# A fused two-layer language tower on one core: counts shared otherwise, weights prepared later, a product of the rank loop on POOL, attention rows read back in parts, the last statistics and the normalisation divided

## The chip, the core and the metric

The kernel runs on one core of a Trainium2 chip. The core has five instruction streams: PE (TensorE, the matrix engine, whose weight loads are listed apart as PEld), DVE (VectorE), ACT (ScalarE), POOL (GpSimd) and SP (SyncE, which here only issues transfers). Each works through its own instructions in order and waits for the others by semaphores; sixteen DMA engines carry the transfers. The metric is the device time of one launch in microseconds, less is better; the median of several runs is compared.

## The reference

The input is 64 sequences of 256 token ids below 68. Each is embedded in 128 columns and goes through two layers. Cut to its steps (layernorms and residuals are written out once):

```python
h = embed_weight[x]                                   # 64 x 256 x 128
p = layernorm(h)
h = h + softmax(tanh((p @ Wa) @ p.T)) @ p             # per sequence
r = layernorm(h)                                      # experts: the best 2 of 8
gate_vals, idx = top_k(r @ router_w, 2)
for e in range(8):
    y = layernorm(r + relu(r @ w1[e] + b1[e]) @ w2[e] + b2[e]) * gamma[e] + beta[e]
    out += sum(where(idx == e, softmax(gate_vals), 0)) * y
h = h + out
h = h + ssd_mixer(layernorm(h))                       # convolution, gated state-space scan, per sequence
m = layernorm(h)                                      # no residual, two triangular products per row
h = h + gelu(m @ tril(W1).T + b1) @ tril(W2).T + b2
```

## The kernel before, in words

Up to the experts no position matters: two positions of a sequence with the same token id have the same row. So attention and experts work on 64 x 68 = 4352 rows, one for each sequence and token id, with the number of times that the id occurs as a weight. The program goes through these stages, one behind the other:

- Token loop, counts (0 to 37.8 us in the profile). PE spreads two sequences' ids over 68 partitions, DVE compares them with the partition's number (`onehot`, L1204). ACT sums the one-hots of the first `2 * COUNT_DVE` = 40 sequences (L993), DVE reduces those of the other 24 at once (L1207); ACT weights the embedding with the counts (L1000). At token step 23 PE transposes weight matrices of later stages into banks, and DVE copies them out (L1213 to L1227) ahead of attention.
- Attention (to 94.5). Four sequences a pass: PE's numerators (L702), products on DVE (L1237, L1251) and POOL (L514, L516), transposes, and router logits in a bank (`logits_of`, L692), which DVE copies at L1259.
- Routing (to 110.9). DVE finds the two best experts of each row and the table `tile_ei`, which says for each of `NX` = 41 tiles of 256 rows which expert it belongs to.
- Rank loop (to 138.6). The list of rows of each tile, `slot_row`, is made by matmuls: in each of 17 passes DVE compares low parts of the places (`lo_hot`, L1311, 512 columns), high parts (`hi_hot`, L1313, 4 x 82 = 328 columns), and multiplies the latter with the row numbers (`hi_row`, L1316); PE sums the products of the two in bank 4.
- Expert stage (to about 300). For each tile SP loads its expert's two weight matrices into a ring of four buffers (`expert_weights`, L406: `up_w` 128 x 1028, `down_w` 128 x 896 float32); POOL gathers its rows by indirect transfers (L524 and around); PE, ACT and DVE compute it. SP reads all attention rows back (`hrows`, L420) in one transfer, at tile 3.
- Combine (to 402), then the sequence stage (to 1035): one sequence a step in a loop of many phases on all engines; each ends with `h3` (L1518) and its bn_stats (L1480) in `h3_bns`.
- Statistics (to 1044): DVE turns the bn_stats of all `NCH` = 128 row blocks into means and variances (L1526 to L1533), ACT takes the root (L1162), DVE the inverse (L1536).
- Triangular stage (to 1131): 32 steps of `TD` = 4 blocks. DVE normalises four blocks into `xn` (L1544), PE transposes them (L960), ACT copies (L1169), PE multiplies (L966), ACT applies gelu (L1173), PE multiplies (L972), DVE adds (L1552) the sum of residual and bias that POOL made (L642), SP stores.

`rolling(engine, body, n, ...)` writes a loop as a software pipeline: the first and last steps are unrolled, the middle is a hardware loop of four steps; `valid(lag)` says whether the phase that lags so many steps is there. `wait_past(engine, name, k)` waits until step k's count of a semaphore, if there is such a step.

## Time and profile before

| | before |
| --- | --- |
| three runs | 1131.87, 1132.24, 1134.05 us (median 1132.24) |
| the profiled execution | 1136.05 us, span 1134.3 |
| mean granted clock of TensorE | 0.943 of 2.4 GHz |
| PE busy | 960.1 us (85%) |
| PE weight loads | 840.8 (74%) |
| DVE | 966.2 (85%) |
| POOL | 842.3 (74%) |
| ACT | 656.7 (58%) |
| DMA packets | 95.31 MB, mean 84 GB/s |

Rows of three views stand below. A row of busy time by stretch has the stretch (start:end, us), its length, then the busy time of PE, PEld, DVE, ACT and POOL with the number of their instructions, the granted clock of TensorE as a share of full speed, the busy share of the DMA engines, and GB/s. A row of the timeline has the start, the time (from the start of the first to the end of the last when several of a kind are joined, "x8"), the engine, the line, the operation, its output and input, and in brackets how long the engine had been idle and what ended that. A row of the groups by line has the number of instructions, then the busy time of all and the mean of one in ns, then the idle time ahead of them.

### The profile page before, as it was taken

Reading aid. Unit: us, or ns where it says so; the run is one execution under the profiler, and the core shown is the slowest. Engines: PE = TensorE matmul, PEld = TensorE weight load, DVE = VectorE, ACT = ScalarE, POOL = GpSimd, SP = SyncE. Lnnn points to the kernel's source line nnn. Section 1 sums busy time; section 2 is a strip of 40 time slices with the busy share of each in tenths; the row PEclk is TensorE's granted clock in tenths of the full one; section 3 lists DMA queues with packets and bytes.
Section 4 is the critical chain, followed back from the end, with each engine's and each line's share of the span. In section 5 each row is a group of like instructions: output and inputs, shape, how many; then the busy total and the mean of one; then the engine's idle time right before and its main releaser. Section 6 shows DMA issues by size and latency. Waiting matters only on the chain. (4 is left out here: it accounts for less than half of the span.)

```text
span 1134.3 us, 27379 instructions
## 1 busy us (share of the span) xinstructions
PE 960.1 (85%) x6319; PEld 840.8 (74%) x6319; DVE 966.2 (85%) x2670; ACT 656.7 (58%) x1886; POOL 842.3 (74%) x1179
## 2 busy tenths in 40 slices
PE   7593679999713259999999999999999999995897
PEld 4153569999612248899999999999999999984665
DVE  7987837777667769999999999999999999996997
ACT  6451045555312246777777777777777777773443
POOL 5471067777377728999999999999999999994453
PEclk9999999999955559999999999999999999996999
DMA  8121098999534410000000000000000000000333
GB/s 229 37 86 41 3 346 324 333 342 327 211 100 127 130 48 22 19 20 18 18 16 18 18 18 18 18 19 17 19 18 18 18 18 18 18 15 1 93 94 109
DMA packets 85745, 95.31 MB, mean 84 GB/s; under 512 B 9346, under 2 KB 70700, under 8 KB 85708
## 3 DMA queue, kind: packets, MB, share of 16 engines
q1 hardware_dynamic: 80908, 85.05, 23.0%
q0 software_dynamic: 4800, 9.84, 3.4%
q8 instruction: 14, 0.23, 0.1%
q14 instruction: 23, 0.19, 0.0%
HBM read 25.37 MB, written 24.90 MB: 44 GB/s over the span
## 5 line engine op out<-in xcount | busy, mean ns | idle before, releaser
L1465 DVE SCALAR_TENSOR_TENSOR late<-bank,tap_col,late 128x255 f32<-128x255 f32 (+2 forms) x384 | 154.9, 473 | 0.0
L521 POOL DMA_INDIRECT early<-xd,slot_row x82 | 79.4, 968 | 69.5 <-DVE slot_row L1319 50.6
L1455 DVE SCALAR_TENSOR_TENSOR late<-bank,tap_col,late 128x255 f32<-128x255 f32 (+2 forms) x192 | 92.2, 480 | 9.4 <-ACT late L1109 4.8
L521 POOL DMA_INDIRECT early<-yd,pos_u x68 | 64.7, 951 | 30.4 <-issue 15.5
L600 POOL TENSOR_TENSOR late<-late 128x512 f32<-128x512 f32 x64 | 81.6, 1275 | 6.5 <-DVE late L1510 3.5
L747 PE MATMUL bank<-down_w,early 128*128 128x128 f32 x656 | 79.7, 275 | 0.0
L642 POOL TENSOR_TENSOR late<-arena,trib_bc 128x512 f32<-128x512 f32 x32 | 42.2, 1322 | 50.4 <-DVE late L1552 47.6
L1029 ACT ACTIVATE early<-bank,up_w 128x256 f32<-128x256 f32 x164 | 68.7, 473 | 17.8 <-PE bank L737 17.8
L772 PE MATMUL bank<-ident,early 128*128 128x128 f32 x34 | 15.2, 448 | 72.5 <-ACT xT L1052 54.6
L747 PEld LDWEIGHTS bank<-down_w,early 128*128 128x128 f32 x656 | 76.5, 192 | 0.0
L612 POOL TENSOR_TENSOR late<-late 128x512 f32<-128x512 f32 x64 | 66.7, 1043 | 8.0 <-DVE late L1432 5.1
L1101 ACT ACTIVATE late<-bank,bias_col,tap_col 128x256 f32<-128x256 f32 x64 | 36.1, 565 | 63.0 <-PE bank L903 62.8
L944 PE MATMUL bank<-win_T,late 128*128 128x256 f32 x256 | 71.9, 404 | 0.0
L737 PE MATMUL bank<-x_hi,up_w 128*128 128x256 f32 x328 | 70.5, 298 | 0.9 <-DMA up_w<-arena 0.8
L1020 ACT CAST x_hi<-bank 128x256 fp32r<-128x256 f32 x41 | 15.3, 373 | 96.0 <-PE bank L757 96.0
L856 PEld LDWEIGHTS bank<-late 128*128 128x128 f32 x512 | 68.1, 194 | 3.5
L593 POOL TENSOR_SCALAR_AFFINE_SELECT late<-late 128x1024 f32<-128x1024 f32 x64 | 70.0, 1093 | 0.5 <-ACT late L1086 0.5
L895 PE MATMUL bank<-wout_T,late 128*128 128x128 f32 x512 | 68.6, 278 | 0.6 <-ACT late L1071 0.6
L903 PE MATMUL bank<-late,win_T 128*128 128x256 f32 x256 | 66.9, 385 | 0.5 <-ACT late L1149 0.5
L566 POOL TENSOR_TENSOR late<-late,d_bc 128x512 f32<-128x512 f32 x64 | 66.8, 1044 | 0.0
L814 PE MATMUL bank<-late 128*128 128x64 f32 x512 | 64.8, 270 | 0.1
L856 PE MATMUL bank<-late 128*128 128x64 f32 x512 | 64.9, 271 | 0.0
(293 smaller groups left out, 3401.0 us busy)
## 6 DMA issues: line engine op xcount, KB each, us to landing
up_w<-arena SPq DMA_DIRECT2D x41, 514.0 KB
down_w<-arena SPq DMA_DIRECT2D x41, 448.0 KB, 4.5
out<-late SPq DMA_DIRECT2D x32, 256.0 KB, 2.3
rows_r<-sd SPq DMA_DIRECT2D x64, 102.0 KB
yd<-early SPq DMA_DIRECT2D x41, 128.0 KB, 4.0
sd<-up_w SPq DMA_DIRECT2D x34, 128.0 KB
late<-late SPq DMA_DIRECT2D x64, 64.0 KB, 1.9
hd<-down_w SPq DMA_DIRECT2D x16, 136.0 KB
```

What stands on the lines that cost most here:

```text
L521: g.indirect_dma_start(out=dst, out_offset=None, in_=src, in_offset=bass.IndirectOffsetOnAxis(ap=rows, axis=0)).then_inc(S[sem], 16)
L593: g.affine_select(out=decay[:, s], in_=decay[:, s], compare_op=ALU.is_ge, fill=0.0, base=0, pattern=[[0, CH], [0, H], [1, P]], channel_mul ...
L600: g.tensor_tensor(gated, y[:, s], zs[:, s], ALU.mult).then_inc(S["k_gt"], 1)
L737: last = mm(u[:, f * N2:(f + 1) * N2], up_w[:, s, w + ft * P:w + (ft + 1) * P], rows[:, s % 2, :], start=(n == 0), stop=(n == 2))
L747: last = mm(bank[4 + s % 2][:, j * D:(j + 1) * D], hid[:, s % 2, ft, j * P:(j + 1) * P], down_w[:, s, ft * D:(ft + 1) * D], start=(ft == 0 ...
L856: last = mm(Y[:, 0 * DI + h * HD:0 * DI + (h + 1) * HD], decay[:, s, 0, h, :], xdt[:, 0, h * HD:(h + 1) * HD], start=True, stop=True)
L895: last = mm(OUT[:, c * D:(c + 1) * D], gT[:, n, c * P:(c + 1) * P], wout_T[:, n, :], start=(n == 0), stop=(n == 1))
L903: last = mm(P_X[:, c * T:(c + 1) * T], win_T[:, DI + c * P:DI + (c + 1) * P], xpos[:, s, :], start=True, stop=True)
L944: last = mm(Z[:, c * DI:(c + 1) * DI], xpos[:, s, c * P:(c + 1) * P], win_T[:, 0:DI], start=True, stop=True)
L1029: last = a.activation(hid[:, s % 2, ft, :], bank[2 * (s % 2) + hb][:, f * N2:(f + 1) * N2], ACT.Relu, bias=up_w[:, s, 2 * F + ft:2 * F + f ...
L1455: v.scalar_tensor_tensor(out=acc[:, s, 2, j:T], in0=P_BC[:, 0:T - j], scalar=tap_col[:, 2, TAPS - 1 - j:TAPS - j], in1=acc[:, s, 2, j:T], ...
L1465: v.scalar_tensor_tensor(out=acc[:, s, n, j:T], in0=P_X[:, n * T:(n + 1) * T - j], scalar=tap_col[:, n, TAPS - 1 - j:TAPS - j], in1=acc[:, ...
```

## The change

Six edits. (1) ACT sums 56 sequences' one-hots and DVE 8 (`COUNT_DVE` 28). PE's weight transposes come after the token loop, and DVE's copies of them after attention. The router logits lie in bank 4, and the logits of the last groups come up to two passes earlier. (2) In the rank loop POOL makes the product with the row numbers; DVE only compares, and PE waits for both. (3) SP starts the loop of expert weights when the tile table is there (`x_tile`) and waits for the row list (`x_slot`) at tile 3; `hi_row` lies in the fourth weight buffer instead of the first. (4) The attention rows are read back in six parts, at six tiles. SP's expert loop is unrolled. (5) The statistics of the first 62 sequences (124 blocks) are taken ahead of the last sequence's output; those of the last two come within the triangular stage's first steps, their root by a power on POOL. (6) Of the four normalisations of a step DVE makes two, ACT two (`m_xa`), as x times inverse plus bias; ACT calls gelu once on a dummy ahead of the stage.

```diff
-        hi_row = up_w[:, 0, 0:HOT * NSL].rearrange("p (q w) -> p q w", w=NSL)
+        hi_row = up_w[:, 3, 0:HOT * NSL].rearrange("p (q w) -> p q w", w=NSL)
...
-        COUNT_DVE = B // 2 - 12
+        COUNT_DVE = B // 2 - 4
...
+            H_LOADS = (10, 14, 18, 22, 26, 30)
+
             def expert_weights(m, r, k):
-                e = sp.value_load(tile_ei[0:1, bass.ds(k, 1)], min_val=0, max_val=E - 1)
+                e = sp.value_load(tile_ei[0:1, k:k + 1], min_val=0, max_val=E - 1)
...
             def expert_sp(m, r, valid):
                 k = 4 * m + r
+                if isinstance(m, int) and k == 3:
+                    sp.wait_ge(S["x_slot"], 1)
                 if valid(0):
                     expert_weights(m, r, k)
-                if isinstance(m, int) and k == 3:
-                    for q in range(4):
-                        sp.wait_ge(S[f"row_st{q}"], ROWS_BEFORE[q])
-                    sp.dma_start(hrows, hd.rearrange("(n p) d -> p n d", p=P)).then_inc(S["ld_h"], 16)
+                if k in H_LOADS:
+                    a, b = (NTILE * (H_LOADS.index(k) + x) // len(H_LOADS) for x in range(2))
+                    sp.dma_start(hrows[:, a:b, :], hd.rearrange("(n p) d -> p n d", p=P)[:, a:b, :]).then_inc(S["ld_h"], 16)
...
-            sp.wait_ge(S["x_slot"], 1)
+            sp.wait_ge(S["x_tile"], 1)
...
-            rolling(sp, expert_sp, NX, 4, 4)
+            for k in range(NX + 4):
+                expert_sp(k // 4, k % 4, lambda lag: lag <= k < NX + lag)
...
+            for c in range(NTILE // 2):
+                o, n = 4 * (c % 2), 2 * c
+                pool.wait_ge(S["x_hit"], c + 1)
+                wait_past(pool, "x_hotu", c - 1)
+                g.tensor_tensor(hi_row[:, o:o + 4, :].rearrange("p (s n) w -> p s n w", s=TOPK), hi_hot[:, o:o + 4, :].rearrange("p (s n) w -> p s n w", s=TOPK),
+                                row_id[:, n:n + 2].unsqueeze(1).unsqueeze(3).to_broadcast([P, TOPK, 2, NSL]), ALU.mult).then_inc(S["x_hotp"], 1)
...
             def mlp_pool(m, r, valid):
                 k = 4 * m + r
+                if isinstance(k, int) and k == 2:
+                    pool.wait_ge(S["f_tail"], 1)
+                    g.tensor_tensor(h3_s[:, 3, NCH - 2 * CH:NCH], h3_s[:, 2, NCH - 2 * CH:NCH], half_pow[:, :].to_broadcast([P, 2 * CH]),
+                                    ALU.pow).then_inc(S["f_sdm"], 1)
                 if valid(0):
...
+                    pool.wait_ge(S["f_nb"], 1)
...
-                if n == 23:
-                    pe.wait_ge(S["ld_rout"], 16 * N_ROUT)
...
+            pe.wait_ge(S["ld_rout"], 16 * N_ROUT)
+            for c in range(4):
+                last = t.transpose(bank[0][:, c * P:(c + 1) * P], win_rows[:, c, :], ident[:, :])
...
-            for k in range(B // GA + 5):
+            for k in range(B // GA + 3):
...
-                if k >= 5:
-                    if k == 5:
-                        pe.wait_ge(S["w_trc"], 3)
-                    logits_of(k - 5)
...
+                if k == 5:
+                    pe.wait_ge(S["e_rden"], 1)
+                last_ones = {B // GA: (k - 5, k - 4), B // GA + 1: (k - 4,), B // GA + 2: (k - 4, k - 3)}
+                for n in last_ones.get(k, (k - 5,)):
+                    if n >= 0:
+                        logits_of(n)
...
             for c in range(NTILE * TOPK // 4):
                 pe.wait_ge(S["x_hot"], c + 1)
+                pe.wait_ge(S["x_hotp"], c + 1)
...
+                    pe.wait_ge(S["m_xa"], k)
...
-            a.activation(h3_s[:, 3, :], h3_s[:, 2, :], ACT.Sqrt, bias=eps_ln[:, :], scale=1.0 / D).then_inc(S["f_sdm"], 1)
+            a.activation(h3_s[:, 3, 0:NCH - 2 * CH], h3_s[:, 2, 0:NCH - 2 * CH], ACT.Sqrt, bias=eps_ln[:, :], scale=1.0 / D).then_inc(S["f_sdm"], 1)
+            a.activation(stat[:, 12:13], eps_ln[:, :], ACT.Gelu)
             def mlp_act(m, r, valid):
                 k = 4 * m + r
+                if valid(0):
+                    act.wait_ge(S["f_nb"], 1 if isinstance(k, int) else 2)
+                    wait_past(act, "m_xt", k - 1)
+                    for c in range(TD // 2, TD):
+                        n = TD * k + c
+                        last = a.activation(xn[:, r % 2, c, :], h3[:, bass.ds(n * P, P)], ACT.Identity, bias=h3_s[:, 1, bass.ds(n, 1)],
+                                            scale=h3_s[:, 4, bass.ds(n, 1)])
+                    last.then_inc(S["m_xa"], 1)
...
-            dve.wait_ge(S["w_tr"], 1)
-            v.tensor_scalar(win_T[:, 0:DI], bank[0][:, 0:DI], 0.5, None, ALU.mult)
...
+            dve.wait_ge(S["w_tr"], 1)
+            v.tensor_scalar(win_T[:, 0:DI], bank[0][:, 0:DI], 0.5, None, ALU.mult)
...
-            v.tensor_copy(tile_ei[:, :], tile_e)
+            v.tensor_copy(tile_ei[:, :], tile_e).then_inc(S["x_tile"], 1)
...
+                wait_past(dve, "x_hotp", c - 1)
+                v.tensor_tensor(four(hi_hot[:, o:o + 4, :]), count_hi.unsqueeze(1).unsqueeze(1).to_broadcast([P, TOPK, 2, NSL]),
+                                wide(pos[:, :, 1, n:n + 2], NSL), ALU.is_equal).then_inc(S["x_hit"], 1)
                 wait_past(dve, "x_hotu", c - 1)
...
-                dve.wait_ge(S["x_hit"], c + 1)
-                v.tensor_tensor(four(hi_row[:, o:o + 4, :], None), four(hi_hot[:, o:o + 4, :], None),
-                                row_id[:, n:n + 2].unsqueeze(1).unsqueeze(3).to_broadcast([P, TOPK, 2, NSL]), ALU.mult).then_inc(S["x_hot"], 1)
+                v.tensor_tensor(four(lo_hot[c % 2]), count_lo.unsqueeze(1).unsqueeze(1).to_broadcast([P, TOPK, 2, P]),
+                                wide(pos[:, :, 2, n:n + 2], P), ALU.is_equal).then_inc(S["x_hot"], 1)
...
+            def spread(a, b):
+
+                dve.wait_ge(S["k_bn"], b // CH)
...
+            def inverse(a, b):
+
+                part = slice(a, b)
+                link(v.reciprocal(h3_s[:, 4, part], h3_s[:, 3, part]))
+                v.scalar_tensor_tensor(out=h3_s[:, 1, part], in0=h3_s[:, 0, part], scalar=-1.0, in1=h3_s[:, 4, part],
+                                       op0=ALU.mult, op1=ALU.mult).then_inc(S["f_nb"], 1)
...
+                if isinstance(k, int) and k == B + 2:
+                    spread(0, NCH - 2 * CH)
                 if valid(3):
...
-            dve.wait_ge(S["k_bn"], B)
-            col = [h3_bns[:, :, c] for c in range(6)]
...
             dve.wait_ge(S["f_sdm"], 1)
-            link(v.reciprocal(h3_s[:, 4, :], h3_s[:, 3, :]))
+            inverse(0, NCH - 2 * CH)
...
-                    for c in range(TD):
+                    for c in range(TD // 2):
...
+                if isinstance(k, int) and k == 3:
+                    dve.wait_ge(S["f_sdm"], 2)
+                    inverse(NCH - 2 * CH, NCH)
+                if isinstance(k, int) and k == 1:
+                    spread(NCH - 2 * CH, NCH)
+                    dve.wait_ge(S["f_st"], 2)
+                    v.tensor_scalar(h3_s[:, 2, NCH - 2 * CH:NCH], h3_s[:, 2, NCH - 2 * CH:NCH], 1.0 / D, EPS_LN, ALU.mult, ALU.add).then_inc(S["f_tail"], 1)
```

The rank loop on DVE before, from its first pass on; `x_hi` and `x_lo` are the two `lo_hot` buffers, `early` as output is `hi_hot`, `up_w` is `hi_row`:

```order
L1311 TENSOR_TENSOR x_hi<-early 128x512 [waits dchain]
L1313 TENSOR_TENSOR early<-early 128x328
L1316 TENSOR_TENSOR up_w<-early 128x328 [waits x_hit]
L1311 TENSOR_TENSOR x_lo<-early 128x512
L1313 TENSOR_TENSOR early<-early 128x328
L1316 TENSOR_TENSOR up_w<-early 128x328 [waits x_hit]
L1311 TENSOR_TENSOR x_hi<-early 128x512 [waits x_hotu]
```

DVE at the same place after the change:

```order
L1342 TENSOR_TENSOR early<-early 128x328 [waits dchain]
L1345 TENSOR_TENSOR x_hi<-early 128x512
L1342 TENSOR_TENSOR early<-early 128x328
L1345 TENSOR_TENSOR x_lo<-early 128x512
L1342 TENSOR_TENSOR early<-early 128x328 [waits x_hotp]
L1345 TENSOR_TENSOR x_hi<-early 128x512 [waits x_hotu]
```

The product is gone from DVE (it stands 17 times on POOL, behind `x_hit`), the two compares have changed places, and from the third pass on the narrow one waits for POOL's product of an earlier pass (`x_hotp`).

DVE at the end of the sequence stage after the change (before, the six statistics stood behind the very last bn_stats, 128 blocks wide):

```order
L1529 BN_STATS h_bns<-arena 128x6 [waits k_fin]
L1529 BN_STATS h_bns<-arena 128x6
L1459 TENSOR_TENSOR late<-h_bns 128x124 [waits k_bn]
L1460 TENSOR_TENSOR late<-h_bns 128x124
L1461 TENSOR_TENSOR late<-h_bns 128x124
L1462 TENSOR_SCALAR late<-late 128x124 [waits dchain]
L1463 TENSOR_TENSOR late<-late 128x124
L1464 SCALAR_TENSOR_TENSOR late<-late 128x124 [waits dchain]
L1561 RECIPROCAL late<-late 128x2 [waits k_fin,k_pw]
L1569 SCALAR_TENSOR_TENSOR arena<-bank,late 128x128 [waits k_hgc,k_out,k_rs]
L1569 SCALAR_TENSOR_TENSOR arena<-bank,late 128x128
```

The six statistics over 124 blocks now stand ahead of the last sequence's reciprocal and output pair.

ACT in the hardware loop of the triangular stage before, two steps:

```order
L1167 REGISTER_ALU
L1169 COPY late<-bank 128x512 [waits m_1,m_xt]
L1173 ACTIVATE late<-bank,trib_col 128x512 [waits m_2,m_1]
L1167 REGISTER_ALU
L1169 COPY late<-bank 128x512 [waits m_1,m_xt]
L1173 ACTIVATE late<-bank,trib_col 128x512 [waits m_2,m_1]
```

ACT in the same loop after, one step (ISA rows set registers of addresses):

```order
L1191 ISA [waits m_xt,f_nb]
L1191 ISA
L1191 ACTIVATE late<-arena,late 128x128
L1191 ISA x2
L1191 ACTIVATE late<-arena,late 128x128
L1198 COPY late<-bank 128x512 [waits m_1,m_xt]
L1202 ACTIVATE late<-bank,trib_col 128x512 [waits m_2,m_1]
```

Two normalisations now stand ahead of each copy, behind a wait for PE's transposes of an earlier step (`m_xt`) and the inverse (`f_nb`).

## Rows read from the trace of the kernel before

**Rows 1.** Busy time by stretch: the expert and the triangular stages
```profile
138.60:300.00 161.40, 143.94 (x1186) 138.67 (x1187) 107.72 (x422) 86.45 (x240) 108.85 (x122) 1.00 0.91 328
...
1053.00:1125.40 72.40, 65.00 (x378) 47.01 (x378) 71.97 (x137) 34.36 (x54) 35.54 (x27) 1.00 0.35 99
```

**Rows 2.** Timeline: token loop, counts, and the start of attention
```profile
24.67 0.40 ACT L993 ACTIVATE early<-onehot 68x256 f32<-68x256 uint8 x1
...
25.83 5.35 DVE L1204 TENSOR_SCALAR onehot<-bank,vocab 68x512 uint8<-68x512 f32 x8 [1.62 <-PE bank L668]
...
31.21 6.55 DVE L1207 TENSOR_REDUCE counts<-onehot 68x24 f32<-68x6144 uint8 x1
37.80 2.44 ACT L1000 ACTIVATE xT<-xT,counts 68x128 f32<-68x128 f32 x8 [12.63 <-DVE counts L1207]
...
39.13 5.39 PE L702 MATMUL bank<-xT 68*68 68x512 f32 x6 [0.81 <-ACT xT L1000]
...
40.95 0.18 DVE L1227 COPY arena<-bank 128x32 f32<-128x32 f32 x1
```

**Rows 3.** Timeline: end of the attention loop
```profile
91.36 3.10 PE L695 MATMUL bank<-router_sb,hT 128*128 128x8 f32 x14
...
94.49 0.44 DVE L1259 COPY early<-bank 128x272 f32<-128x272 f32 x1 [4.19 <-PE bank L695]
```

**Rows 4.** Timeline: rank loop on DVE, second and last passes
```profile
112.00 0.50 DVE L1316 TENSOR_TENSOR up_w<-early 128x328 fp32r<-128x328 f32 x1
112.42 0.69 DVE L1311 TENSOR_TENSOR x_lo<-early 128x512 fp32r<-128x512 f32 x1
...
136.74 0.50 DVE L1316 TENSOR_TENSOR up_w<-early 128x328 fp32r<-128x328 f32 x1
```

**Rows 5.** Timeline: products on POOL and DVE in the attention loop
```profile
58.40 1.03 POOL L514 TENSOR_TENSOR early<-down_w 68x512 f32<-68x512 f32 x1 [0.76 <-DVE down_w L1237]
58.90 1.08 DVE L1251 TENSOR_TENSOR early<-down_w,xT 68x512 f32<-68x512 f32 x1
...
59.40 1.48 POOL L516 TENSOR_TENSOR down_w<-down_w,stat 68x512 f32<-68x512 f32 x1
...
89.62 0.69 DVE L1251 TENSOR_TENSOR early<-down_w,xT 68x512 f32<-68x512 f32 x1
```

**Rows 6.** Groups by line, 500 to 900 us: a narrower product on POOL
```profile
L618 POOL TENSOR_TENSOR late<-late 128x256 f32<-128x256 f32 x42 | 25.9, 616 | 5.6
```

**Rows 7.** Timeline: statistics between the sequence and triangular stages
```profile
1034.50 0.61 DVE L1518 SCALAR_TENSOR_TENSOR arena<-bank,late 128x128 f32<-128x128 f32 x2 [1.86 <-PE bank L895]
...
1035.25 5.37 POOL L642 TENSOR_TENSOR late<-arena,trib_bc 128x512 f32<-128x512 f32 x4 [2.81 <-DVE arena L1518]
...
1036.68 1.45 DVE L1529 TENSOR_TENSOR late<-h_bns 128x128 f32<-128x128 f32 x1
...
1040.63 0.28 DVE L1532 TENSOR_TENSOR late<-late 128x128 f32<-128x128 f32 x1
...
1041.27 0.40 ACT L1162 ACTIVATE late<-late,eps_ln 128x128 f32<-128x128 f32 x1 [6.84 <-DVE late L1533]
1041.70 0.95 DVE L1536 RECIPROCAL late<-late 128x128 f32<-128x128 f32 x1 [0.47 <-ACT late L1162]
...
1043.95 2.05 PE L960 MATMUL bank<-ident,late 128*128 128x128 f32 x8 [9.54 <-DVE late L1544]
...
1046.64 1.28 ACT L1173 ACT_TABLE_LOAD   x1
```

**Rows 8.** Timeline: last steps of the triangular stage
```profile
1123.30 2.06 DVE L1544 TENSOR_SCALAR late<-arena,late 128x128 f32 x4
...
1125.41 0.66 PE L960 MATMUL bank<-ident,late 128*128 128x128 f32 x4 [0.17 <-DVE late L1544]
...
1125.91 1.02 PE L966 MATMUL bank<-late,tri_T 128*128 128x512 f32 x2
...
1126.77 1.05 PE L972 MATMUL bank<-tri_T,late 128*128 128x128 f32 x8
```

More of the change, by code:

```diff
@@ L694, in logits_of @@
                 for n in range(k * GA * V // P, (k + 1) * GA * V // P):
-                    last = mm(bank[0][:, n * E:(n + 1) * E], hT[:, n * P:(n + 1) * P], router_sb[:, :], start=True, stop=True)
+                    last = mm(bank[4][:, n * E:(n + 1) * E], hT[:, n * P:(n + 1) * P], router_sb[:, :], start=True, stop=True)
                 last.then_inc(S["r_lg"], 1)
-            for k in range(B // GA + 5):
+            for k in range(B // GA + 3):
                 if k < B // GA:
@@ L1251, in _ @@
                     v.tensor_tensor(xrows[:, q], crows[:, (k - 2) % 3], rstd_h[:, q, :].unsqueeze(2).to_broadcast([V, GA, D]), ALU.mult).then_inc(S["at_x"], 1)
+            dve.wait_ge(S["w_tr"], 1)
+            v.tensor_scalar(win_T[:, 0:DI], bank[0][:, 0:DI], 0.5, None, ALU.mult)
+            v.tensor_copy(win_T[:, DI:BANK], bank[0][:, DI:BANK]).then_inc(S["w_trc"], 1)
+            dve.wait_ge(S["w_tr"], 2)
+            v.tensor_copy(win_T[:, BANK:NZX], bank[1][:, 0:P])
+            v.tensor_copy(windt_T[:, :], bank[1][:, P:P + H])
+            link(v.tensor_copy(normw_col[:, :], bank[1][:, P + H:P + H + DI // P]))
+            v.tensor_scalar(tap_col[:, :, :], tap_col[:, :, :], 0.5, None, ALU.mult)
+            v.tensor_scalar(bias_col[:, :], bias_col[:, :], 0.5, None, ALU.mult)
+            for c in range(DI // P):
+                last = v.tensor_scalar(wout_T[:, c, :], bank[1][:, (2 + c) * P - 64:(3 + c) * P - 64], normw_col[:, c:c + 1], None, ALU.mult)
+            last.then_inc(S["w_trc"], 1)
+            dve.wait_ge(S["w_tr"], 3)
+            v.tensor_tensor(tri1_T[:, :], bank[2][:, 0:P], upper[:, :], ALU.mult)
+            v.tensor_tensor(tri2_T[:, :], bank[2][:, P:2 * P], upper[:, :], ALU.mult)
+            v.tensor_copy(up_t[:, :, 2 * F:W12], bank[2][:, 2 * P:2 * P + E * FT].rearrange("p (e c) -> p e c", e=E)).then_inc(S["w_trc"], 1)
             def each(ap):
@@ L1258, in _ @@
             dve.wait_ge(S["w1_cut"], 2)
-            link(v.tensor_copy(logits[:, :, :].rearrange("p n e -> p (n e)"), bank[0][:, 0:NTILE * E]))
+            link(v.tensor_copy(logits[:, :, :].rearrange("p n e -> p (n e)"), bank[4][:, 0:NTILE * E]))
             for s in range(TOPK):
@@ L1379, in combine_dve @@
                     v.bn_stats(g_bns[:, s, :], h2[:, r, :]).then_inc(S["n_bn"], 1)
-                    dve.wait_ge(S["ld_h"], 16)
+                    dve.wait_ge(S["ld_h"], 16 * 6)
                     dve.wait_ge(S["n_bn"], NX + k + 1)
@@ L1423, in _ @@
             P_X, P_BC, Z, SEG, Y, TURN, SC, OUT = bank
+            def spread(a, b):
+                dve.wait_ge(S["k_bn"], b // CH)
+                part = slice(a, b)
+                col = [h3_bns[:, part, c] for c in range(6)]
+                v.tensor_tensor(h3_s[:, 0, part], col[1], col[4], ALU.add)
+                v.tensor_tensor(h3_s[:, 1, part], col[1], col[4], ALU.subtract)
+                link(v.tensor_tensor(h3_s[:, 2, part], col[2], col[5], ALU.add))
+                v.tensor_scalar(h3_s[:, 0, part], h3_s[:, 0, part], 0.5, None, ALU.mult)
+                link(v.tensor_tensor(h3_s[:, 3, part], h3_s[:, 1, part], h3_s[:, 1, part], ALU.mult))
+                v.scalar_tensor_tensor(out=h3_s[:, 2, part], in0=h3_s[:, 3, part], scalar=D / 4.0, in1=h3_s[:, 2, part],
+                                       op0=ALU.mult, op1=ALU.add).then_inc(S["f_st"], 1)
+            def inverse(a, b):
+                part = slice(a, b)
+                link(v.reciprocal(h3_s[:, 4, part], h3_s[:, 3, part]))
+                v.scalar_tensor_tensor(out=h3_s[:, 1, part], in0=h3_s[:, 0, part], scalar=-1.0, in1=h3_s[:, 4, part],
+                                       op0=ALU.mult, op1=ALU.mult).then_inc(S["f_nb"], 1)
             def step(m, r, valid):
```

62 lines of the change are left out of this document (19 added, 43 removed).

## The prediction

> **What bounds the kernel now.** I read the busy time by stretch first, then the timeline where two stretches meet, and the groups by line for prices. No engine bounds the whole span. In the expert stage the DMA engines are busy 0.91 of 161.40 us and move 328 GB/s, PE is next with 143.94 us; in the triangular stage DVE is busy 71.97 of 72.40 us with PE at 65.00, ACT at 34.36 and POOL at 35.54 [rows 1]. Two ACT instructions a step and 54 of them make 27 steps: 2.68 us a step. Ahead of attention ACT waits 12.63 us for DVE's count reduction [rows 2]; at the end of attention DVE waits 4.19 us for PE's logits [rows 3]. In the rank loop DVE runs without a gap: 16 passes lie between 112.00 and 136.74, 1.546 us each [rows 4]. Between the last sequence and the first transposes of the triangular stage PE stands idle 9.54 us behind DVE [rows 7]. The sequence stage, more than half of the span, is not touched, so only these five places can give or take time.
>
> **Counts.** ACT's last of 40 counts starts at 24.67 and takes 0.40; 16 more end at 25.07 + 16 x 0.40 = 31.5. DVE's reduction over 24 sequences took 6.55 us, over 8 it takes a third, 2.2. It starts when the one-hots end (31.21 now), and DVE stood still 1.62 us ahead of the last ones because PE did the weight transposes in the middle of its token loop; these now come after the loop, beneath the reduction. So 31.21 - 1.62 + 2.2 = 31.8, where ACT's first weighting started at 37.80 [rows 2]: **-6.0** (-4.4 if the pause stays, -6.3 if ACT's counts alone end it).
>
> **Weight copies.** DVE's copies end at 40.95 + 0.18 = 41.13, beside the first half of PE's numerators, which start at 39.13 and need 5.39/6 x 2 = 1.8 us [rows 2]: the numerators end within 0.2 us of them, so taking the copies away gains nothing there. They now stand where DVE waits 4.19 us for the logits [rows 3]; the stretch from 39.13 to 41.13 bounds them by 2.0 us. **0**; without that cover they would cost 2.0.
>
> **Last logits.** Two sequence groups' logits are issued earlier, about 4 of the last 14 matmuls, 3.10/14 = 0.22 each [rows 3]: **-0.9** (0 to -1).
>
> **Rank loop.** The product with the row number, L1316, goes from DVE to POOL. On DVE it holds 0.50 us and the next instruction starts 0.42 after it, so DVE alone would need 1.546 - 0.42 = 1.126 a pass [rows 4]. On POOL a product of 512 columns takes 1.03 [rows 5] and one of 256 takes 0.616 [rows 6]; 328 columns lie between, 0.74. If the two engines ran freely beside each other, DVE's 1.126 would be the pass: 17 x -0.42 = -7.1. But a row says that they don't: DVE's L1251 takes 0.69 alone and 1.08 when it is issued 0.50 us into a POOL product, and the POOL product issued during it then takes 1.48 instead of 1.03. The three together last from 58.40 to 60.88, 2.48 us, against 1.03 + 0.69 + 1.03 = 2.75 one behind the other [rows 5]: they run in turns, and 0.27/2 = 0.13 us is hidden at each handover. A pass has POOL's product and two DVE products with two handovers: 0.74 + 1.126 - 0.26 = 1.61, 17 x 0.06 = **+1.1**. Fully one behind the other with nothing hidden it is 0.74 + 0.50 + 0.69 = 1.93, +6.5. PE's rank matmuls wait one semaphore more, but they are behind DVE already.
>
> The Trainium skill, SBUF — State Buffer, section "Who interferes with whom", says that a VectorE instruction with two SBUF inputs contends with a GpSimd instruction that reads SBUF, and that the one that comes second blocks for the whole instruction. The stretched products of [rows 5] agree with the contention; by the rule's wording the handover hides nothing, and the edit meant to unload DVE would cost what rival B below gives.
>
> **Expert weights.** SP now waits for the tile table alone, and loads the weights of tiles 0, 1 and 2 while the rank loop runs (the factors of the rank matmul moved from the first to the fourth buffer for this). A tile is 128 x (1028 + 896) x 4 B = 0.985 MB, three are 2.96 MB. At the stage's 328 GB/s that is 9.0 us, at 328/0.91 = 360 it is 8.2 [rows 1]. As the stage is a stream of DMA bytes, what is moved ahead of it comes off its end, in a stretch where the queues have nothing else to do: **-8.5**. The lower bound is what is won when PE paces: 3 steps x (161.40 - 143.94)/41 = -1.3. Reading the attention rows back in six parts moves the same bytes; as they no longer stand as one block ahead of a tile's weights this is smoother, and I count 0. SP's unrolled loop issues the same transfers.
>
> **Statistics.** Now the first transposes start at 1043.95, 8.84 us after DVE's last output pair L1518 ends (1034.50 + 0.61). DVE's statistics stand in between, and slowly: POOL's four residual sums L642 run from 1035.25 for 5.37 us, and DVE's L1529 takes 1.45 beside them where L1532, as wide, takes 0.28 behind them [rows 7]. After the change the statistics of 62 sequences stand ahead of the last L1518, where DVE waits 1.86 us for PE and POOL has no sum to do (L642 waits for the inverse now): six instructions at 0.28 are 1.7 us, which fits. Behind L1518 stay the last bn_stats (0.9, an estimate out of the 1.57 us up to L1529), the reciprocal 0.95, a product 0.28, and half of the first normalisation, (1043.95 - 1042.65)/2 = 0.65: 2.8 in all, **-6.0**. The two last sequences' statistics come back in steps 1 and 3 as nine narrow instructions of about 0.14, half of L1532: **+1.3**. Together -4.7; if the early ones run at 1.45 they overflow the wait by 3 to 4 us, and -1 is left; -6 if the tail hides.
>
> **Gelu's table.** ACT loaded it, 1.28 us, ahead of the first gelu at 1046.64 [rows 7]; it is now loaded by a dummy right behind the square root, where ACT is idle. **-1.0** (0 to -1.28, as the pipeline's fill covers some).
>
> **Normalisation shared.** DVE keeps two of four instructions, 2.06/2 = 1.03 us less a step [rows 8], so 2.68 - 1.03 = 1.65: it no longer bounds. ACT takes two activations of 128 columns, 0.40 at most each by the square root [rows 7], on top of 34.36/27 = 1.27 [rows 1]: 2.07. PE needs 0.50 for the transposes (1125.41 to 1125.91), 0.86 for the first product (to 1126.77) and 0.89 to 1.05 for the second [rows 8]: 2.25 to 2.41, I take 2.32, and PE is the bound. With about 28 of the 32 steps outside fill and drain: 28 x (2.68 - 2.32) = **-10.1** (at most 28 x 0.43 = -12.0). POOL's sums stay at 35.54/27 = 1.32 a step [rows 1], below all of these.
>
> Sum: -6.0 + 0 - 0.9 + 1.1 - 8.5 - 4.7 - 1.0 - 10.1 = -30.1. The profiled execution took 1136.05 (span 1134.3), 3.8 above the median 1132.24; from 1136.05 the sum leads to 1105.95, so against the median I forecast 1102.1.
>
> **The rivals.** A, POOL's product runs free beside DVE: the rank loop gives -7.1 instead of +1.1, 1093.9. For it: DVE's compares write more than they read, their inputs being broadcast columns. Against: [rows 5]. B, whole-instruction exclusion: +6.5, 1107.5; for it the 1.08 us row, against it the 2.48 us that the three took. C, the triangular stage goes on needing PE's present 65.00/27 = 2.41 a step [rows 1] and the 0.17 us in which PE waits for a normalisation [rows 8], now of two engines: 2.58 a step, 28 x 0.10 = -2.8, 1109.4. D, the expert stage is paced by PE (0.89 of it busy), and the early loads give only -1.3: 1109.3.
>
> Slower is one mechanism: ACT, whose order is normalise, copy, gelu, becomes a serial chain with PE, since the normalisation of a step waits in one queue with the copy that waits for PE. A step then is 2 x 0.40 + 0.66 + 0.60 + 1.02 + 0.69, some 3.8 us (0.66 and 1.02 of [rows 8]; 0.60 and 0.69 stand for copy and gelu, which share the 1.27): 28 x 1.1 = +31 against -20.0 from all else, 1143. It decides from 2.68 + 22.3/28 = 3.48 us a step. Against it: normalisation runs one step ahead of the transposes and two buffers of xn let it.
>
> **How the numbers follow.** The forecast has 0.50 (its own range 1098 to 1107), A 0.13, B 0.12, C 0.12, D 0.10, the serial ACT 0.03. The range 1093 to 1113 holds A and each of B, C and D alone; it leaves out slower, and two of B, C and D together. Against 0.2% (2.3 us, about what a measurement tells from no change) all cases but the last are faster: 0.95; B, C and D together with an overflowing statistics part could meet the bound, 0.02 the same; 0.03 slower.
>
> **What would show it.** The first weighting of ACT near 31.8. Rank passes of 1.6 us, DVE's compares or POOL's product longer than 0.69 and 0.74 where they overlap (1.13 speaks for A, 1.93 for B). The three first tiles' weights on the DMA during the rank loop, and the expert stage shorter by 8 us at the same 328 GB/s. PE's wait ahead of the first transposes at some 3.5 instead of 9.54 us, no table load between copy and gelu. Triangular steps of 2.3 us with PE busy throughout; DVE or ACT with idle time. Wrong would be above all a step that ends on another engine, or early statistics that delay the last L1518.

## The result, and the profile after

The changed kernel takes 1119.72 us (median of 4 runs, 1118.58 to 1121.03), the kernel before 1133.14 beside it: a ratio of 0.9883, 95% interval 0.9865 to 0.990. That is 13.4 us faster, where 30 were forecast; the time lies above the stated range. The profiled executions have spans of 1134.3 and 1119.3 us, 15.0 apart, and this difference can be followed from place to place.

First the timeline of the changed kernel at the places that part the stages (start, time, engine, line, operation, tiles, idle time before and what ended it):

```profile
31.88 2.44 ACT L1020 ACTIVATE xT<-xT,counts 68x128 f32<-68x128 f32 x8 [0.28 <-DVE counts L1236]
...
86.14 2.24 PE L710 MATMUL bank<-router_sb,hT 128*128 128x8 f32 x10
...
86.48 0.18 DVE L1279 COPY arena<-bank 128x32 f32<-128x32 f32 x1
...
88.42 0.44 DVE L1288 COPY early<-bank 128x272 f32<-128x272 f32 x1 [1.76 <-PE bank L710]
...
132.61 0.24 DVE L1348 TENSOR_SCALAR slot_row<-bank 128x82 uint32<-128x82 f32 x1 [1.83 <-PE bank L742]
...
138.61 0.66 PE L776 MATMUL bank<-ident,early 128*128 128x128 f32 x2 [6.04 <-DMA early<-xd,slot_row]
...
145.71 1.95 PE L766 MATMUL bank<-down_w,early 128*128 128x128 f32 x16
...
298.99 3.73 PE L766 MATMUL bank<-down_w,early 128*128 128x128 f32 x32
...
1032.00 0.61 DVE L1569 SCALAR_TENSOR_TENSOR arena<-bank,late 128x128 f32<-128x128 f32 x2 [0.68 <-DVE late L1561]
...
1036.16 1.09 PE L980 MATMUL bank<-ident,late 128*128 128x128 f32 x4 [4.25 <-DVE late L1586]
...
1045.67 0.66 PE L980 MATMUL bank<-ident,late 128*128 128x128 f32 x4 [0.15 <-DVE late L1586]
...
1110.47 0.60 PE L980 MATMUL bank<-ident,late 128*128 128x128 f32 x4
```

They answer to [rows 2, 3, 7, 8]. Four rows of the kernel before are needed beside them, from its timeline: the row list, the first tile's and the last two tiles' products with the down weights, and the fifth step of the triangular stage.

```profile
138.41 0.24 DVE L1319 TENSOR_SCALAR slot_row<-bank 128x82 uint32<-128x82 f32 x1 [1.17 <-PE bank L723]
...
154.35 0.83 PE L747 MATMUL bank<-down_w,early 128*128 128x128 f32 x6
...
301.52 3.73 PE L747 MATMUL bank<-down_w,early 128*128 128x128 f32 x32
...
1053.21 0.66 PE L960 MATMUL bank<-ident,late 128*128 128x128 f32 x4 [0.67 <-DVE late L1544]
```

Read as differences of starts (and of the end of the x32 group), they part the 15.0 us:

| stretch, up to | before | after | moved by | of which here | forecast |
| --- | --- | --- | --- | --- | --- |
| counts: ACT's first weighting | 37.80 | 31.88 | -5.92 | -5.9 | -6.0 |
| attention: copy of the logits | 94.49 | 88.42 | -6.07 | -0.15 | -0.9 |
| routing and rank loop: row list | 138.41 | 132.61 | -5.80 | +0.3 | +1.1 |
| expert stage: end of the last down product | 305.25 | 302.72 | -2.53 | **+3.3** | **-8.5** |
| combine and sequences: last output pair | 1034.50 | 1032.00 | -2.50 | 0.0 | 0 |
| statistics, gelu's table: step 5's transposes | 1053.21 | 1045.67 | -7.54 | -5.0 | -5.7 |
| triangular steps: the last transposes | 1125.41 | 1110.47 | -14.94 | -7.4 | -10.1 |

Five of seven steps are within 0.8 us. The expert stage is 11.8 us off, the steps of the triangular stage 2.7. The stage where bytes were moved ahead got longer: by 3.3 us in this pair of profiles, by 2.4 in the mean of five profiles of the changed stage (169.2 us from the row list on, 166.8 before).

The busy time by stretch of the changed kernel (stretch, length, PE, PEld, DVE, ACT, POOL, clock, DMA share, GB/s) shows where:

```profile
132.00:144.00 12.00, 4.48 (x19) 3.67 (x18) 1.09 (x3) 1.66 (x5) 8.21 (x9) 1.00 0.40 121
144.00:169.00 25.00, 23.11 (x186) 22.84 (x187) 14.59 (x57) 14.98 (x39) 16.27 (x19) 0.93 0.65 230
...
194.00:219.00 25.00, 21.74 (x179) 20.40 (x178) 16.56 (x65) 12.76 (x36) 15.55 (x18) 1.00 0.99 341
...
244.00:269.00 25.00, 23.30 (x194) 22.00 (x193) 17.47 (x70) 14.02 (x41) 17.26 (x20) 1.00 1.00 354
```

and of the kernel before:

```profile
138.60:150.00 11.40, 2.19 (x9) 1.82 (x10) 0.88 (x3) 0.74 (x2) 8.41 (x9) 1.00 0.73 281
150.00:175.00 25.00, 21.64 (x166) 20.72 (x165) 12.64 (x51) 13.86 (x35) 14.19 (x17) 1.00 0.98 324
...
175.00:275.00 100.00, 96.84 (x821) 93.94 (x821) 76.03 (x298) 58.00 (x165) 72.14 (x83) 1.00 0.93 337
```

Before, the DMA engines were idle for 11.4 x 0.27 + 25 x 0.02 = 3.6 us of the stage's first 36; after, for 12 x 0.60 + 25 x 0.35 = 16.0 us of the first 37. These 12.4 us are the 8.5 that were moved ahead and the 3.3 by which the stage grew, within 0.6. Why they stood idle is in the changed kernel's waits of SP's queue, SPq (line of the waiting transfer, what it waited for, us in total, times, the longest):

```profile
SPq L413 <- DVE early L1368: 26.2, 26, 7.1
...
SPq L411 <- ACT early L1049: 9.0, 1, 9.0
```

The ring has four buffers. With three filled during the rank loop and the fourth at 133.5, SP stood 9.0 us at tile 4's up weights until tile 0's activations freed a buffer, and 7.1 us more at its down weights; and tile 0 could not begin before its rows were gathered, which needs the row list. Before, the first tiles' weights and then the attention rows' block of 2.2 MB filled the same time; now the rows came in parts at tiles 10 to 30, into stretches with a share of 0.93 to 1.00.

The last row of the kernel before shows a second reason, which [rows 1] hides in a mean over the whole stage. From 175 to 275 us PE was busy 96.84 of 100 us and the DMA engines 0.93: there PE, not the bytes, was nearest to its limit. The changed kernel has it the other way round (first row below). With short down weights, an experiment below, PE is the bound (second row):

```profile
175.00:275.00 100.00, 91.45 (x757) 86.86 (x756) 70.80 (x278) 53.16 (x150) 67.80 (x76) 1.00 0.97 339
...
175.00:275.00 100.00, 98.30 (x843) 96.23 (x842) 78.66 (x311) 59.57 (x169) 75.07 (x86) 1.00 0.80 260
```

Even then only 843 matmuls fall into the stretch where the kernel before had 821, 2.7% more. So in this stretch of the kernel before, fewer bytes could have brought some 3 us at most; it is the parts that made DMA its bound.

### The profile page after: what moved, and what is told of

Its sections match the earlier page's. It is cut to its first block and busy times, and to the rows that moved or that the text cites. A ratio compares the mean times of both kernels' runs of the same rounds, so it can differ in the third digit from the quotient of the medians.

```text
span 1119.3 us, 27336 instructions
## 1 busy us (share of the span) xinstructions
PE 960.2 (86%) x6319; PEld 840.6 (75%) x6319; DVE 938.8 (84%) x2599; ACT 687.3 (61%) x1983; POOL 860.3 (77%) x1197
```

## The experiments

Theory A: bytes that go through the ring early turn into idle DMA time, and the parts take time from a stretch that DMA bounds. Theory B varies with the run and stands in what was expected. Ratios are to the kernel before on the same chip. A stage's length here is from the row list to the end of the last down product; the five profiles with the changed kernel's expert stage have 168.1 to 170.1 us, so less than 2 us of a single profile says nothing.

**The changed kernel again**, as a base for the others:

> The changed kernel as it is, beside the others of this group on the same chip: a ratio of 0.988 to the kernel before, as measured first, and the base from which the others of the group are read.

Measured: 1118.52 us, ratio 0.9875 (0.9858 to 0.9892).

**Attention rows in one transfer at tile 3.**

```diff
-                if k in H_LOADS:
-                    a, b = (NTILE * (H_LOADS.index(k) + x) // len(H_LOADS) for x in range(2))
...
+                if k == 3:
+                    sp.dma_start(hrows, hd.rearrange("(n p) d -> p n d", p=P)).then_inc(S["ld_h"], 16)
```

> The changed kernel with one edit taken back: the attention rows come in one transfer at tile 3, as before, instead of six parts at tiles 10 to 30. Everything else as changed. Theory A (the early weights left the DMA engines idle while the ring of four buffers was full, and the six parts now take 2.2 MB, some 6.8 us, out of a later stretch that DMA bounds): the expert stage becomes about 6 to 7 us shorter, from 1119.7 to about 1113; tile steps from tile 6 on near 3.7 us instead of 3.89. Theory B (the stage got longer because the tile loop's transfers are issued otherwise, unrolled and with the early weights out of step, the parts are not to blame): no change, 1118 to 1121.

Measured: 1116.57 us, ratio 0.9835 (0.9819 to 0.9851); stage 166.1 us. Against the changed kernel that is 5 us by the ratios and 3 by the stage, less than the 6 to 7 expected: the block has a price too. From 175 to 275 us PE is busy 98.09 us and the DMA engines 0.94: without the parts PE paces this stretch again. From the timeline, PE's first transposes now wait 10.46 us for their gathered rows, where they waited 6.04:

```profile
143.05 0.66 PE L775 MATMUL bank<-ident,early 128*128 128x128 f32 x2 [10.46 <-DMA early<-xd,slot_row]
```

**Weights late again, parts kept.**

```diff
-            sp.wait_ge(S["x_tile"], 1)
+            sp.wait_ge(S["x_slot"], 1)
```

> The changed kernel with one edit taken back: SP starts the expert weights when the row list is there, as before; the six parts of the attention rows stay. Theory A: the early weights were worth about 3 us (the first matmul by down weights of the first tile came 8.6 us earlier where the row list came 5.8 us earlier), so 1119.7 goes to about 1122 to 1123. Theory B (early weights put the loop out of step): faster than 1119.7. My forecast's own term would say 8.5 us slower, 1128.

Measured: ratio 0.9876 (0.9859 to 0.9893), stage 169.9 us: no change, with an uncertainty of some 2.7 us, so no sign even of the 3 us that theory A left to early weights. The first transposes come only 1 us later (7.08 us of waiting for 6.04), and SP issues tile 4's down weights at 155.18 us for 152.57: 8.5 us' worth of transfers moved, and the ring passed on 2.6.

**Weights late and one block** (both edits above).

> Both edits of the expert stage taken back (weights wait for the row list, attention rows in one transfer at tile 3), SP's unrolled loop stays. Theory A: the stage is as long as before, 166.8 us from the row list to the last down matmul, so 1119.7 - 3.3 = about 1116 to 1117; the early weights in the presence of the block (this against the run with the block alone) are worth 2 to 4 us. Theory B (unrolling costs): stage 170 us, no faster than 1119.7.

Measured: ratio 0.9858 (0.9835 to 0.988), stage 167.0 us against 166.8 before the change. The unrolled loop of SP costs nothing that shows. With the block too the early weights are worth little: 0.9 us of stage (166.1 to 167.0), less than two profiles can tell from nothing, and 2.6 us by the ratios, whose intervals meet. The block against the parts, now with late weights, is 2.9 us of stage and 2 by the ratios, which also meet.

**Only tile 0's weights early.**

```diff
-                if isinstance(m, int) and k == 3:
+                if isinstance(m, int) and k == 1:
                     sp.wait_ge(S["x_slot"], 1)
```

> The changed kernel with only tile 0's weights ahead of the row list; tiles 1 to 3 follow it. Theory A (nothing of the early bytes comes off the end, since tile 4's issue waits for tile 0's result, which waits for the gather behind the row list): same time as the changed kernel, ratio 0.987 to 0.988. My forecast's term (bytes moved ahead come off the end): two thirds of 8.5 us lost, slower by 5.6 us, 0.9925.

Measured: ratio 0.9875 (0.9856 to 0.9893), the same as the changed kernel; stage 170.5 us. Two MB less moved ahead, nothing lost: theory A, and against the forecast's term (0.9925).

**One block behind the first transposes.**

```diff
+                if k == 3:
+                    sp.wait_ge(S["f_tr"], 1)
+                    sp.dma_start(hrows, hd.rearrange("(n p) d -> p n d", p=P)).then_inc(S["ld_h"], 16)
```

> The changed kernel with the attention rows in one transfer at tile 3, issued only when PE has transposed the first tile's gathered rows, so that it falls between the first gathers and the ring's next free buffer. Theory A (the end of the expert stage is set by when tile 4's weights may be issued, plus the bytes from there on; the ring of four is full until then): the first transposes stay at 6.0 us behind the row list (10.4 in the run with the block at once), and the stage falls to 163 to 164 us from 170.1: 6 us faster than the changed kernel. Theory B (the parts cost by something other than their bytes in the DMA-bound stretch): no better than the block at once, 4 us faster.

Measured: 1117.66 us, ratio 0.9866 (0.9846 to 0.9886), stage 168.0: not told apart from the changed kernel, and no better than the block at once, so the 6 us of theory A are not there, and theory B's 4 are not shown. The first transposes came as expected, but the third tile's gather then stood beside the block:

```profile
138.63 0.66 PE L776 MATMUL bank<-ident,early 128*128 128x128 f32 x2 [6.10 <-DMA early<-xd,slot_row]
140.60 0.69 PE L776 MATMUL bank<-ident,early 128*128 128x128 f32 x2 [1.31 <-DMA early<-xd,slot_row]
...
147.90 0.69 PE L776 MATMUL bank<-ident,early 128*128 128x128 f32 x2 [4.05 <-DMA early<-xd,slot_row]
```

**Parts at tiles 3 to 8** (`H_LOADS = (3, 4, 5, 6, 7, 8)`).

> The changed kernel with the six parts at tiles 3 to 8 instead of 10 to 30. Theory A (they fall where the DMA share is 0.65, and not where it is 0.93 or more): the pace from tile 10 on is 3.7 us instead of 3.9 and the stage 2 to 4 us shorter, ratio 0.9845 to 0.986. Theory B (their bytes cost the same wherever they stand in the stage): no change, 0.9875.

Measured: ratio 0.9852 (0.9832 to 0.9873), stage 168.7 us. The median lies on theory A's side, but the interval meets that of the changed kernel: inconclusive.

**Up weights a step ahead of down weights on SP**, with the parts and with the block:

```diff
+            def expert_down(r, k):
+                e = sp.value_load(tile_ei[0:1, k:k + 1], min_val=0, max_val=E - 1)
                 wait_past(sp, "f_y", k - 3)
...
                     expert_weights(m, r, k)
+                    if k < 4:
+                        expert_down(r, k)
+                if 5 <= k <= NX:
+                    expert_down((k - 1) % 4, k - 1)
```

> The changed kernel with SP's order altered: from tile 4 on the up weights of a tile are issued one step ahead of the down weights of the tile before, so that they don't stand behind the down weights' wait (7.1 us at tile 4, 26 us in all). Six parts stay. Theory A (the DMA engines stand idle while the ring is full and SP waits in order; the early weights only make it full sooner): tile 5's up weights go out near 149 to 151 us instead of 155, and the stage falls by 1.5 to 4 us from 168 to 170 us; ratio 0.985 to 0.986. Theory B (from tile 6 on DMA bandwidth alone bounds): no change, 0.9875.

> The same order of SP with the attention rows in one transfer at tile 3 as in the first run of this study. Theory A: 2 to 4 us faster than that run (ratio 0.9835), about 0.981. Theory B: no faster.

Measured: ratios 0.9975 (0.9963 to 0.9986) and 0.9976 (0.9965 to 0.9988), stage 182.7 and 181.0 us: 11 us and more slower, which neither theory had. Filling the ring sooner this way is no gain at all. PE's waits from 160 to 300 us are, with the parts, for gathers, 19.5 us of them (what waited, for what, us, times, the longest):

```profile
PE bank L783 <- DMA early<-xd,slot_row: 19.5, 15, 2.3
```

against 8.7 in the changed kernel, same stretch (columns as above):

```profile
PE bank L776 <- DMA early<-xd,slot_row: 8.7, 11, 1.9
```

Whether the gathers queue behind the weights, or SP's second read of the table per tile delays the transfers, wasn't tried.

**Attention rows during the rank loop.** Routing no longer needs most of the columns by then; 28 of the 34 blocks are read behind the early weights, six at tile 3.

```diff
+                if k == 2:
+                    sp.wait_ge(S["x_hit"], 1)
+                    for a, b in ((0, 12), (14, 30)):
+                        sp.dma_start(hrows[:, a:b, :], hd.rearrange("(n p) d -> p n d", p=P)[:, a:b, :]).then_inc(S["ld_h"], 16)
+                if k == 3:
+                    for a, b in ((12, 14), (30, 34)):
...
```

> The changed kernel with 28 of the 34 blocks of attention rows read back during the rank loop, behind the three early tiles' weights, into columns that routing no longer uses (1.8 MB), and the other six at tile 3. Theory A (bytes that don't go through the ring and leave the stage come off its end): pace 3.7 us a tile, stage 163 to 164 us from the row list on, instead of 168 to 170; ratio 0.982. Theory B (rows cost only by where they collide with the first gathers, which the block at once does and this one not): 4 us better than the block, too, 0.980. Theory C (nothing moved ahead comes off): 0.9875.

Measured: 1113.67 us, ratio 0.9805 (0.9785 to 0.9826), the lowest of the kernels that leave nothing out; stage 165.2 us. Against the parts, the 1.8 MB that don't pass the ring do come off the end: they are 5.6 us at 328 GB/s, the stage is 4.0 us shorter than the mean of the five profiles (169.2), and the ratio is 0.007 below that of the changed kernel, 8 us with an uncertainty of some 3. Against the block at tile 3 it is 0.9 us of stage, and the intervals meet, so theories A and B are not told apart. The first tile starts 1.0 us later than in the changed kernel, where the block cost it 4.4:

```profile
139.62 0.66 PE L780 MATMUL bank<-ident,early 128*128 128x128 f32 x2 [7.05 <-DMA early<-xd,slot_row]
...
146.32 1.95 PE L770 MATMUL bank<-down_w,early 128*128 128x128 f32 x16
...
294.07 3.73 PE L770 MATMUL bank<-down_w,early 128*128 128x128 f32 x32
```

**The same, weights late.** SP waits for `x_slot` between these rows and the first weights.

> As the run before, but SP starts the expert weights when the row list is there. Theory A (the ring makes early weights worth only what tile 0's start gains, 6.0 to 7.0 us behind the row list): 0.7 to 1.5 us slower than the run before. The forecast's term: 8.5 us slower.

Measured: ratio 0.9824 (0.9799 to 0.9849), stage 164.5 us. Third pair, same answer: the stage is no longer, and the intervals meet, 2 us apart; the forecast's 8.5 us are excluded. In the three pairs the early weights change the stage by -0.7 (169.2, the mean of the five, for 169.9), -0.9 and +0.7 us.

**Short down weights.**

```diff
-                sp.dma_start(down_w[:, r:r + 1, :], down_t[:, bass.ds(e, 1), :]).then_inc(S[f"ld_d{r}"], 16)
+                w = W3 if k < 4 else 128
+                sp.dma_start(down_w[:, r:r + 1, 0:w], down_t[:, bass.ds(e, 1), 0:w]).then_inc(S[f"ld_d{r}"], 16)
```

> The changed kernel with only 128 of the 896 columns of the down weights loaded from tile 4 on, 0.86 MB a tile instead of 1.25 (gathers and stores counted). What is left out: most down weights and the biases behind them, so that the numbers computed are others. Theory A (bytes set the pace of a tile): PE becomes the bound, 3.42 us a tile instead of 3.9, stage 152 to 156 us; 14 us faster than the changed kernel, ratio 0.975. Theory B (the gathers' latency or waits in SP's order set it): 0 to 4 us faster.

Measured: ratio 0.9769 (0.9756 to 0.9783), stage 157.1 us. From the first to the fortieth tile's down product it is (285.85 - 146.28)/39 = 3.58 us a tile, in the changed kernel (298.99 - 145.71)/39 = 3.93: in the changed kernel bytes set the pace, as theory A has it, up to PE, which then is busy 143.91 of 154.20 us:

```profile
146.28 1.95 PE L767 MATMUL bank<-down_w,early 128*128 128x128 f32 x16
...
285.85 3.73 PE L767 MATMUL bank<-down_w,early 128*128 128x128 f32 x32
```

```profile
132.80:287.00 154.20, 143.91 (x1209) 140.52 (x1210) 108.83 (x429) 88.11 (x245) 108.97 (x123) 1.00 0.71 231
```

**Rank product back on DVE.** The product with `row_id` is DVE's third instruction of a pass again.

> The changed kernel with the product with the row numbers back on DVE (three DVE products a pass, POOL idle in the rank loop). The trace after shows 1.551 us a pass against 1.546 before, so theory A (DVE and POOL take turns, so that nothing is won): 0 to -0.5 us, 1119.2 to 1119.7. The rival that POOL's product saved something elsewhere (PE's start, the drain of the loop): +1 us or more.

Measured: ratio 0.9867 (0.9849 to 0.9885), not told apart from the changed kernel, as theory A has it; the row list comes 0.02 us earlier (132.59 for 132.61):

```profile
132.59 0.24 DVE L1342 TENSOR_SCALAR slot_row<-bank 128x82 uint32<-128x82 f32 x1 [1.17 <-PE bank L734]
```

**Normalisation back on DVE.**

```diff
-                    for c in range(TD // 2):
+                    for c in range(TD):
...
-                    act.wait_ge(S["f_nb"], 1 if isinstance(k, int) else 2)
...
-                    last.then_inc(S["m_xa"], 1)
```

> The changed kernel with the four normalisations of a step back on DVE. The trace after has 2.400 us a step against 2.674 before, 27 steps: theory A (the share of ACT is worth just this, since PE paces now): 7.4 us slower than the changed kernel, ratio 0.9945 to the kernel before. My forecast's term said 10.1 us. Theory B (part of the gain is the earlier gelu table and POOL's later sums): 4 us or less.

Measured: 1126.68 us, ratio 0.995 (0.9933 to 0.9966), 8.2 us slower than the changed kernel beside it: theory A. DVE is the bound again, 59.58 of 60 us:

```profile
1050.00:1110.00 60.00, 53.89 (x314) 38.76 (x313) 59.58 (x113) 28.60 (x45) 29.53 (x23) 1.00 0.34 96
```

**All statistics behind the last bn_stats.**

```diff
-                if isinstance(k, int) and k == B + 2:
-                    spread(0, NCH - 2 * CH)
...
+            spread(0, NCH)
             dve.wait_ge(S["f_sdm"], 1)
-            inverse(0, NCH - 2 * CH)
+            inverse(0, NCH)
```

> The changed kernel with all 64 sequences' statistics behind the last bn_stats again (no early part, no tail in the triangular steps; gelu's table still loaded ahead, POOL's sums still behind the inverse). Theory A: the early statistics took 5.0 us off between the last output pair and the fifth step, so the time goes up by 4 to 5 us. Theory B (what slowed the statistics before were POOL's residual sums beside them, and these now wait for the inverse anyway): six instructions at 0.3 instead of 1.45 us, so undoing the early part costs only 2 us, less the tail that goes, 0 to 1.5 us.

Measured: 1121.66 us, ratio 0.9903 (0.9886 to 0.992), 3.1 us slower than the changed kernel, with an uncertainty of some 2.7: between the theories, and the time excludes neither. The trace shows both. With POOL's sums behind the inverse the statistics run fast though nothing is early, 0.37 us where [rows 7] has 1.45:

```profile
1032.11 0.37 DVE L1456 TENSOR_TENSOR late<-h_bns 128x128 f32<-128x128 f32 x1
...
1035.48 4.94 POOL L654 TENSOR_TENSOR late<-arena,trib_bc 128x512 f32<-128x512 f32 x4 [7.15 <-DVE late L1467]
...
1036.93 1.09 PE L976 MATMUL bank<-ident,late 128*128 128x128 f32 x4 [6.64 <-DVE late L1581]
```

Here the first transposes come 1036.93 - 1031.00 = 5.9 us after the output pair, before 8.84, in the changed kernel 1036.16 - 1032.61 = 3.55: of the 5.3 us, 2.4 are the move. The other 2.9 come with POOL's sums out of the way: the six statistics together take 1.76 us where they took 5.31 (1035.92 to 1041.23), and 0.7 of the difference goes to the product that ACT's share needs and to normalisations that now run beside the sums.

## Why the prediction was wrong, step by step

**Counts**: as forecast, -5.92 for -6.0. ACT weights at 31.88, the forecast's 31.8.

**Weight copies**: 0 as forecast; they end at 86.66, inside PE's last logits (86.14 to 88.38).

**Last logits**: -0.15 for -0.9. Four of fourteen matmuls did go ahead, but the last ten start at 86.14, 0.7 us later than 91.36 less the 5.92 won by then. The four stand in PE's own queue ahead of the transposes that lead to the last ten: these start at 84.35, where the kernel before had them at 89.55, which less 5.92 is 83.63. Work moved ahead on an engine that has no gap there is not saved.

**Rank loop**: +0.2 us for +1.1, by the mechanism named (turns with part of each handover hidden), and rivals A and B fall. With routing it is the table's 0.3. The changed kernel's pass is 1.55 us, and where DVE's narrow compare runs beside POOL's product it takes 1.03 us instead of 0.50:

```profile
108.98 1.03 DVE L1342 TENSOR_TENSOR early<-early 128x328 f32<-128x328 f32 x1
...
109.93 0.68 DVE L1345 TENSOR_TENSOR x_lo<-early 128x512 fp32r<-128x512 f32 x1
110.09 1.12 POOL L532 TENSOR_TENSOR up_w<-early 128x328 fp32r<-128x328 f32 x1 [0.43 <-DVE early L1342]
110.54 1.02 DVE L1342 TENSOR_TENSOR early<-early 128x328 f32<-128x328 f32 x1
```

What was moved off DVE came back as the longer compare. The rule of the Trainium skill (SBUF — State Buffer, "Who interferes with whom": a VectorE instruction with two SBUF inputs and a GpSimd one that reads SBUF block each other for the whole instruction) names the contention; the 1.93 us a pass that its wording would give is not what the trace shows.

**Expert weights**: the failed step. "What is moved ahead of it comes off its end" was forecast as -8.5; the stage got 3.3 us longer. Three things stand in its place. The ring: weights moved ahead fill the four buffers sooner, and SP then waits for the first tile, which waits for the gather; three pairs of runs, and the run with one tile early, put their worth at 0 within 1 us by the stage and at 0 to 2.6 by the ratios. PE's pace: from 175 to 275 us PE was busy 96.84 of 100 us before the change, so the premise that the stage is a stream of DMA bytes, read off a mean of 0.91, did not hold there. And the rows: reading them back in parts was counted at 0 as "the same bytes", but they left a stretch in which the DMA engines now stand idle for one where they became the bound (0.97, with PE at 91.45); the block against the parts is worth 3 us of stage, and 5 by the ratios with early weights (0.9835 for 0.9875 to 0.9883), 2 with late ones. Rival D had the size of the first (-1.3), and its mechanism, PE's pace, is in the rows beside the buffers; in the pairs with the block and with rows in the rank loop, where PE is busy 97.38 to 98.16 of these 100 us, no run parts the two. With the parts, where DMA is the bound, only the buffers are left.

**Statistics and table**: -5.0 for -5.7. The early part fits the wait, as forecast: it starts at 1029.50 and ends at 1031.25, and the last output pair waits 0.68 us where it waited 1.86. The run with the statistics behind shows that more than half of the gain up to the first transposes comes with POOL's sums out of the way, which the forecast had counted into the move. Behind the pair 3.55 us stay for the 2.8 reckoned: the first normalisations now run beside the sums and take 1.71 us up to the transposes (1034.45 to 1036.16), not 0.65.

**Normalisation**: -7.4 for -10.1; PE paces, as forecast, but with 2.400 us a step for 2.32. Its work is what was reckoned, 62.04/27 = 2.30; the term was too large by a wait of 0.10 a step, which it left out. The steps come in fours, of 2.25, 2.49, 2.25 and 2.65 us. The two long ones end with PE's weight load waiting for DVE (0.33 and 0.49 us), whose two normalisations take 1.56 to 1.63 us beside POOL's sum and 0.59 ahead of it:

```profile
1101.88 1.56 DVE L1586 TENSOR_SCALAR late<-arena,late 128x128 f32 x2
...
1102.03 1.32 POOL L658 TENSOR_TENSOR late<-arena,trib_bc 128x512 f32<-128x512 f32 x1 [1.21 <-DVE late L1601]
...
1103.49 0.66 PE L980 MATMUL bank<-ident,late 128*128 128x128 f32 x4 [0.30 <-DVE late L1586]
...
1108.22 0.66 PE L980 MATMUL bank<-ident,late 128*128 128x128 f32 x4
...
1108.73 0.59 DVE L1586 TENSOR_SCALAR late<-arena,late 128x128 f32 x2
```

This is the wait that rival C named, in half of the steps; that POOL's sum is its cause is read from the overlap, as no run moved the sum. Over the 27 steps PE is busy 62.04 of 64.80 us, where DVE had 71.97 of 72.40 in [rows 1]:

```profile
1045.60:1110.40 64.80, 62.04 (x378) 46.60 (x379) 52.40 (x82) 53.80 (x108) 35.11 (x27) 1.00 0.39 110
```

ACT is busy 53.80/27 = 1.99 us a step, within the 2.07 reckoned; the serial chain did not come.

## What to carry to other kernels

Prefetch through a ring is worth what it gives the first consumer, not its bytes: before counting bytes as saved, ask when the buffer behind the last prefetched one comes free, and what else could use the queue until then. Take the busy shares from the steady part of a stage, not from a mean that holds its start: here the mean named DMA, the steady part PE. A transfer that looked badly placed may have been filling such a hole; move it only to a time when the queue is idle and the target is free, as in the runs with the rows read during the rank loop. And work moved from DVE to POOL is saved only if the two may run at once: look for a pair in the trace that already overlaps and compare its times with the same instructions alone.

## What was not expected of the hardware

Beside POOL's sums two of DVE's strided statistics took 1.45 us each, and 0.37 when the sums came later. Two normalisations of DVE took 1.63 us beside such a sum and 0.59 ahead of it; whether moving the sum would give that back was not run. And the run that issued up weights a step sooner, with a second read of the tile table, was slower by 11 us or more (ratio 0.9975 for 0.9875), with PE waiting 19.5 us for gathers; its cause stays open.
